# Expert results gathered and added inside the next stage's schedule, and a feed-forward with gate and up products one tile earlier

**Profiler page.** One profiled execution on the slowest core, in us unless ns is written; L12 is line 12 of the kernel. 1 busy time (PEld: TensorE's weight loads), 2 busy tenths in 40 slices (PEclk: granted clock), 3 DMA queues, 4 the chain that ended last, 5 costly groups with the idle time before them and its releaser, 6 DMA issues. The chain is left out here.

```text
span 4695.8 us, 59548 instructions
## 1 busy us (share of the span) xinstructions
PE 3777.1 (80%) x19097; PEld 2612.5 (56%) x19160; DVE 2895.3 (62%) x5364; ACT 1830.4 (39%) x3714; POOL 1566.4 (33%) x1463
## 2 busy tenths in 40 slices
PE   3888977897099999988798189985885888887887
PEld 2555556786078888877687044443553333333555
DVE  5566546555545554446565467777885566664887
ACT  2555543342054555544343044431221355554221
POOL 2655525444654554425443500000001433330000
PEclk8888878999599999989899589987997799998999
DMA  5888901454200000001454300000001454440000
GB/s 133 264 219 251 278 21 68 149 172 132 73 1 1 1 1 1 1 11 64 143 167 149 107 1 1 1 0 14 0 0 35 97 104 84 95 81 13 9 13 14
DMA packets 221649, 348.35 MB, mean 74 GB/s; under 512 B 34632, under 2 KB 126266, under 8 KB 215226
## 3 DMA queue, kind: packets, MB, share of 16 engines
q1 hardware_dynamic: 198714, 260.66, 18.9%
q0 software_dynamic: 22656, 84.24, 7.9%
HBM read 166.29 MB, written 169.87 MB: 72 GB/s over the span
## 5 line engine op out<-in xcount | busy, mean ns | idle before, releaser
L2681 DVE TENSOR_REDUCE ab_nmx<-banks 128x1 f32<-128x512 f32 x512 | 334.8, 686 | 222.7 <-PE banks L2497 221.9
L1628 POOL TENSOR_TENSOR lb_pq<-lb_pq,lb_rr 128x512 f32<-128x512 f32 x192 | 203.6, 1066 | 371.7 <-DVE lb_rr L1524 369.4
L2735 POOL DMA_DIRECT2D ab_kT<-in_ab_ones x4 | 2.1, 534 | 920.9 <-POOLq L2886 920.8
L2623 ACT ACTIVATE ab_pt<-banks 128x512 f32<-128x512 f32 x512 | 273.8, 601 | 89.2 <-PE banks L2507 78.1
L2507 PE MATMUL banks<-ab_qT,ab_kT 49*128 49x512 f32 x512 | 228.9, 493 | 57.0 <-ACT ab_pt L2623 52.1
L1519 DVE TENSOR_REDUCE lb_nmx<-banks 128x2 f32<-128x512 f32 x192 | 132.0, 687 | 219.9 <-PE banks L1255 218.8
L1403 ACT ACTIVATE lb_pq<-banks,lb_nmx 128x256 f32<-128x256 f32 x384 | 178.5, 470 | 225.9 <-DVE lb_nmx L1519 224.3
L2497 PE MATMUL banks<-ab_kT,ab_qT 48*128 48x512 f32 x512 | 236.5, 510 | 29.5 <-DMA ab_kT<-ab_spill 18.8
L2507 PEld LDWEIGHTS banks<-ab_qT,ab_kT 49*128 49x128 f32 x512 | 92.7, 194 | 269.0 <-ACT ab_pt L2623 158.9
L347 ACT ACTIVATE da_pt<-banks 128x512 f32<-128x512 f32 (+1 forms) x384 | 175.0, 536 | 22.3 <-PE banks L265 20.1
L547 POOL TENSOR_TENSOR da_pt<-da_pt,w_da_tri 128x384 f32<-128x384 f32 x128 | 145.5, 1136 | 108.3 <-ACT da_pt L347 108.0
(11 more groups left out here) (546 smaller groups left out, 11328.9 us busy)
## 6 DMA issues: line engine op xcount, KB each, us to landing
moe_xs<-zero SPq DMA_DIRECT2D x71, 512.0 KB, 11.1
moe_ys<-zero SPq DMA_DIRECT2D x71, 512.0 KB, 10.8
moe_a_w_raw<-in_moe_w SPq DMA_DIRECT2D x48, 512.0 KB, 4.6
moe_b_w_raw<-in_moe_w SPq DMA_DIRECT2D x48, 512.0 KB, 4.6
da_spill<-da_hi SPq DMA_DIRECT2D x128, 128.0 KB, 2.4
ab_spill<-ab_hi SPq DMA_DIRECT2D x128, 128.0 KB
da_qT<-da_spill POOLq DMA_DIRECT2D x32, 384.0 KB, 6.1
da_kT<-da_spill POOLq DMA_DIRECT2D x32, 384.0 KB
```

Source lines behind the costliest of these rows:

```text
L1628: nc.gpsimd.tensor_tensor(pq[:, n % RING, :, :], pq[:, n % RING, :, :], bcast(rr[:, n % RING, :], 2, 2 * P), ALU.mult).then_inc(s_p, 1)
L2623: nc.scalar.activation(pt[:, s % RING, :], ps[:, EXP_BANK + s % 3, :], ACT.Exp, scale=AB_D ** -0.5).then_inc(s_e, 1)
L2681: nc.vector.tensor_reduce(nmx[:, g % 2, col:col + 1], ps[:, MAX_BANK + n % 3, :], op=ALU.max, axis=AX.X, negate=True).then_inc(s_mx, 1)
```

**Timings so far.**

| what | value |
|---|---|
| time, median of 3 | 4671.91 us (4664.62 to 4675.45) |
| the profiled execution: its own time, its span | 4697.64 us, 4695.8 us |
| TensorE busy, VectorE busy | 3777.1 us (80%), 2895.3 us (62%) |
| ScalarE busy, GpSimd busy | 1830.4 us (39%), 1566.4 us (33%) |
| weighted additions of expert rows, first to last start | 1165.9 to 1248.2 us, and 2592.8 to 2674.2 us |
| residual additions of the first feed-forward, 32 tiles | first start 3255.9, last 3587.1 us |
| residual additions of the second feed-forward, 32 tiles | first start 4362.1, last 4692.0 us |

**Computes.**

```python
x = x + attn_a_L0(layernorm(x))     # differential attention
x = x + experts(layernorm(x))       # router, 2 of 8 experts per token, and a shared expert
x = x + attn_b_L0(layernorm(x))     # windowed attention and a routed one
x = x + experts(layernorm(x))
x = x + state_space(layernorm(x))   # gated, with a short convolution and a scan
x = x + fp4_ffn(layernorm(x))
x = x + attn_b_L1(layernorm(x))     # full attention
x = x + fp4_ffn(layernorm(x))

# experts, for the parts that matter here
topk_probs, topk_idx = jax.lax.top_k(softmax(flat @ router_w + router_b), 2)
mixed = einsum('ted,te->td', expert_out, weights)     # weights: topk_probs at topk_idx
return shared_out + mixed

# fp4_ffn: fp4_linear rounds both operands in blocks of 16 values to a grid of 8 magnitudes
h = silu(fp4_linear(x, w_gate)) * fp4_linear(x, w_up)
return fp4_linear(h, w_down)
```

**Change tried.** The expert stage ends when its results are stored. A `Choice` holds the places and weights of every token's two rows, outlives the stage, and is handed to the next one, which gathers and adds in its own slots: for batch b from 32 slots (attention) or 18 slots (state space) before the batch's slot 0. Statistics, roots and scales go batch by batch too; in the state space the normalised rows are made by ScalarE in place of VectorE. In the feed-forward, gate and up of tile t+2 are multiplied in step t (before: of tile t+1), VectorE's product comes ahead of the end of the tile before, and the residual enters the bank of the down product as an identity product, so that ScalarE copies the sum to the residual in place of VectorE's addition.

```diff
+class Choice:
+    def gather(self, b, t, k, rows, done):
+        self.core.nc.gpsimd.indirect_dma_start(
+            rows[k][t], None, self.ys[:, :],
+            bass.IndirectOffsetOnAxis(ap=self.place[:, b, t, k:k + 1], axis=0)).then_inc(done, 16)
+    def add(self, b, k, rows):
+        nc, res = self.core.nc, self.core.res
+        for t in range(NT):
+            last = nc.vector.scalar_tensor_tensor(res[:, b, t, :], rows[k][t], self.tw[:, b, t, k:k + 1],
+                                                  res[:, b, t, :], ALU.mult, ALU.add)
+        return last
@@ experts @@
+                for k in range(2):
+                    sp.wait_ge(s_stored[k], 16 * ((UNITS + 1 - k) // 2))
-                for b in range(B):
-                    combine(b)
-                for b in range(B):
-                    gather(b)
@@ routed_attention @@
-    spare = [(-19, "dots", 0), (-15, "rank", 0), (-13, "rank", 1), (-10, "xlo", 0)]
+    spare = [(-24, "add", 0), (-23, "add", 1), (-22, "stats", 0), (-20, "scales", 0), (-19, "dots", 0), (-15, "rank", 0), (-13, "rank", 1), (-10, "xlo", 0)]
-               (15, "back", 0)]
+               (15, "back", 0)] + [(n - 32, "fetch", n) for n in range(TOPK * NT)]
+    roots = [(-21, "root", 0)]
-                std_of_tokens(core, act, s_std)
-                act.wait_ge(s_ssq, 1)
-                nc.scalar.activation(tmp[:, 0, :, :], s2[:, :, :], ACT.Sqrt, bias=core.eps[:, :], scale=1.0)
-                nc.scalar.activation(tmp[:, 1, :, :], s2[:, :, :], ACT.Sqrt, scale=float(C)).then_inc(s_rms, 1)
+                def root(b):
+                    act.wait_ge(s_stats, b + 1)
+                    nc.scalar.activation(core.std[:, b, :], core.mv[:, b, :, 1], ACT.Sqrt, bias=core.eps[:, :], scale=1.0)
+                    nc.scalar.activation(tmp[:, 0, :], tmp[:, 2, :], ACT.Sqrt, bias=core.eps[:, :], scale=1.0)
+                    nc.scalar.activation(tmp[:, 1, :], tmp[:, 2, :], ACT.Sqrt, scale=float(C)).then_inc(s_root, 1)
+                def fetch(b, n):
+                    if n == 0 and b:
+                        pool.wait_ge(s_added, 2 * b)
+                        filled(pool, ("x", b - 1, 1))
+                        pool.wait_ge(s_hn, b)
+                    choice.gather(b, n // TOPK, n % TOPK, fetched, s_fetch)
                 def normal_rows(b):
+                    pool.wait_ge(s_scales, b + 1)
@@ state_space @@
-    vector_table = [(-15, "normal", 0), (-12, "conv", 0), ...
+    vector_table = [(-17, "add", 0), (-15, "scale", 0), (-12, "conv", 0), ...
+    pool_table = [(-18, "fetch", 0)]
+    scalar_table = [(-16, "root", 0), (-15, "normal", 0), (-11, "u", 0), ...
+                def normal(b, i):
+                    act.wait_ge(s_shift, b + 1)
+                    if b:
+                        filled(act, ("x", b - 1, KC - 1))
+                    for t in range(NT):
+                        last = nc.scalar.activation(core.xn[:, t, :], core.res[:, b, t, :], ACT.Identity,
+                                                    bias=shift[:, t:t + 1], scale=core.rstd[:, b, t:t + 1])
+                    last.then_inc(s_xn, 1)
+                def add(b, i):
+                    dve.wait_ge(s_fetch, 16 * TOPK * NT * (b + 1))
+                    for k in range(TOPK):
+                        dve.drain()
+                        choice.add(b, k, fetched).then_inc(s_added, 1)
+                    dve.drain()
+                    token_stats(core, dve, b)
+                    dve.drain().then_inc(s_stats, 1)
@@ fp4_ffn, TensorE @@
                 def step(t, k):
-                    if there(t, 1):
-                        gate_up(t + 1, 1 - k)
+                    if not first(t):
+                        pe.wait_ge(s_res, t)
+                    nc.tensor.matmul(ps[:, 7, 0:C], core.ident[:, :], res[:, t, :], start=True, stop=False)
+                    if there(t, 2):
+                        turn_x(t + 2, k)
                     pe.wait_ge(s_q, t + 3)
...
                     last.then_inc(s_hTp, 1)
                     if there(t, 2):
-                        turn_x(t + 2, k)
+                        gate_up(t + 2, k)
                     pe.wait_ge(s_hT, t + 1)
-                    if not first(t):
-                        pe.wait_ge(s_res, t)
                     for m in range(F4_IC):
                         last = nc.tensor.matmul(ps[:, 7, 0:C], hT[:, k, m, :], w["f4_dT"][:, m, :],
-                                                start=(m == 0), stop=(m == F4_IC - 1))
+                                                start=False, stop=(m == F4_IC - 1))
@@ fp4_ffn, ScalarE @@
                 def step(t, k):
-                    if there(t, 1):
-                        silu(t + 1, 1 - k)
+                    if there(t, 3):
+                        normalised(t + 3, 1 - k)
+                    if there(t, 2):
+                        copy_x(t + 2, k)
                     act.wait_ge(s_hTp, t + 1)
...
-                    if there(t, 3):
-                        normalised(t + 3, 1 - k)
                     if there(t, 2):
-                        copy_x(t + 2, k)
+                        silu(t + 2, k)
+                    act.wait_ge(s_y, t + 1)
+                    nc.scalar.copy(res[:, t, :], ps[:, 7, 0:C]).then_inc(s_res, 1)
@@ fp4_ffn, VectorE @@
                 def finish(t):
-                    dve.wait_ge(s_y, t + 1)
-                    nc.vector.tensor_tensor(res[:, t, :], ps[:, 7, 0:C], res[:, t, :], ALU.add).then_inc(s_res, 1)
                     if store:
                         return
-                    dve.drain()
+                    dve.wait_ge(s_res, t + 1)
                     nc.vector.bn_stats(core.stats[:, 0, :], res[:, t, :])
...
+                    if there(t, 1):
+                        product(t + 1, 1 - k)
                     if there(t, -1):
                         finish(t - 1)
-                    if there(t, 1):
-                        product(t + 1, 1 - k)
```

More of the change, by code:

```diff
@@ L601, with __init__, experts @@
 ROWS = SPARE + SPARES * UNIT
-def experts(core, w, a, tag, load_next=None, shared_first=B):
+class Choice:
+    def __init__(self, core, w, space, tag):
+        self.core, self.ys = core, w["moe_ys"]
+        self.place = space.enter_context(core.nc.sbuf_tensor(f"{tag}_place", [P, B, NT, TOPK], U32))
+        self.tw = space.enter_context(core.nc.sbuf_tensor(f"{tag}_tw", [P, B, NT, TOPK], F32))
+    def gather(self, b, t, k, rows, done):
[8 more added lines that the diff above has]
+        return last
+def experts(core, w, a, tag, choice, load_next=None, shared_first=B):
     nc, ps = core.nc, core.ps
@@ L675, in experts @@
         s_stored = [sem(f"stored{k}") for k in range(2)]
-        s_gather = [sem(f"gather{k}") for k in range(2)]
         per_batch = 16 * NT * TOPK
@@ L1033, in take @@
                         dve.drain().then_inc(s_ysb, 1)
-                def combine(b):
-                    dve.wait_ge(s_gather[b % 2], per_batch * (b // 2 + 1))
-                    for k in range(TOPK):
-                        dve.drain()
[L1039 to L1046, removed]
                 nc.vector.memset(before[:, 0, :], 0.0)
@@ L1097, in scatter @@
                                 xr[slot(i)][:, t, :], None).then_inc(s_scatter[b % 2], 16)
[L1099 to L1110, removed]
                 for i in range(-2, N):
@@ L1159, in spread @@
         return slots
-    odd, vector_jobs, pool_jobs = spread(table), spread(spare), spread(fill_in)
+    odd, vector_jobs, pool_jobs, scalar_jobs = spread(table), spread(spare), spread(fill_in), spread(roots)
     place = {}
@@ L1185, in routed_attention @@
         xl, hn, (hn_hi, hn_lo) = sb("xl", [P, NT, C]), core.xn, pair("hn", [P, NT, C])
+        fetched = [[x[:, t, :] for t in range(NT)] for x in (xl, hn)]
         raw = core.xnT
@@ L1200, in routed_attention @@
         s_wl = [sem(f"wl{i}") for i in range(3)]
-        s_std, s_ssq, s_rms, s_ready, s_ml, s_whi, s_wlo, s_wh = (
-            sem(n) for n in ("std", "ssq", "rms", "ready", "ml", "whi", "wlo", "wh"))
+        s_fetch, s_added, s_stats, s_root, s_scales, s_ready, s_ml, s_whi, s_wlo, s_wh = (
+            sem(n) for n in ("fetch", "added", "stats", "root", "scales", "ready", "ml", "whi", "wlo", "wh"))
         s_dots, s_row, s_prow, s_rank, s_hot, s_back, s_xl, s_raw, s_xhi, s_xlo, s_hnhi, s_hn = (
@@ L1504, in _ @@
                         heavy_out((s - 9) // 6)
+                    for kind, b, i in scalar_jobs.get(s, ()):
+                        root(b)
                     if 0 <= s + 2 < NS:
@@ L1548, in empty, with add, stats, scales @@
                             token_stats(core, dve, b)
+                def add(b, k):
+                    if k == 0:
+                        dve.wait_ge(s_fetch, 16 * TOPK * NT * (b + 1))
+                    dve.drain()
+                    choice.add(b, k, fetched).then_inc(s_added, 1)
+                def stats(b):
+                    dve.drain()
```

(94 more changed lines are left out.)

24 lines of the change are left out of this document (8 added, 16 removed).

**Forecast.** It saw only gathers and additions running around both expert layers, with TensorE idle for 110 us before the state space. Terms: -70 - 72 + 12 + 15 - 47 = -162 us, 4672 to 4510 us, range 4460 to 4570.

**Outcome.** New time over old: 0.965, so faster.

| | before | after |
|---|---|---|
| time, median of 4 | 4668.26 us (4664.32 to 4675.45) | 4503.09 us (4498.41 to 4518.29) |
| ratio, 95% interval | | 0.965 (0.9623 to 0.9677) |
| the profiled execution: its own time, its span | 4697.64 us, 4695.8 us | 4518.29 us, 4516.5 us |

The account below looks back on a forecast made before the run.

Parts of the forecast that it names:

- The feed-forward: Both feed-forward stages: a tile falls from 10.6 to 9.9 us, 0.75 us times 62, minus 47 us.
- The joints: After each expert layer only the first batch's fetch stays: first minus 72 with 2 taken back, second minus 72 us.
- the start of the attention's block up to its scaling of a weight: First joint: the block's start was put at about 9 us as before, ahead of the 2.8 us scaling.
- landing, sums, statistics, root and scales: First joint, after eight gathers: 9 us for landing, sums and statistics, then 4 us for root and scales.
- 1189 us: First joint: time near which the attention's first normalised rows would begin, against 1263.7 us before.
- from the stored results to the first transposes: Second joint, ahead of the state space: about 28 us against some 100 before, minus 72 us.
- The work hidden in the attention: Inside the attention: plus 12 us, as ScalarE loads a root table and the exponential's again in every batch.
- The work hidden in the state space: Inside the state space: plus 15 us, from 5 us more VectorE work per batch of 60, partly exposed.
- VectorE's own loop: Feed-forward: would fall to 9.4 us a tile without the 0.42 us addition and the waits for normalised rows.
- the 0.6 us wait for ScalarE's copy: Feed-forward: TensorE's wait per tile for the copied result, which with a 0.5 us identity product makes 9.75 us.

**Why the prediction was right in its sum, and which of its terms were wrong.**

The kernel went from 4668.26 to 4503.09 us. The main cause: before the change nothing but gathers and additions ran for eight batches behind each expert stage, with TensorE idle; after it only the first batch stands there, and TensorE idles 39.3 us ahead of the state space where it idled 110.0. With the old order put back at one joint alone, and the old stage behind it, the kernel took 4573.63 us (first joint, 70.5 us more) and 4531.97 us (second, 29 us more: 64 us lost at the joint, 36.6 won back inside the state space). The feed-forward is the second cause: with the old one put back the kernel took 4561.07 us (58 us). The three undone parts add up to 157.5 us of the 165; the other 8 us are less than the spread of the single runs (11 to 21 us), and were not looked for further.

**The joints (forecast -70 and -72 us): right in kind, 5 us too small and 8 us too large.** With the old code put back they took 136.0 and 109.4 us where the changed kernel takes 60.9 and 45.4, so the gains are 75 and 64 us. At the first, the start of the attention's block up to its scaling of a weight was taken as 9 us, the length it had with all roots in it, and took 5.8 without them; landing, sums, statistics, root and scales took 9.8 us, not 13. Besides, the prediction's own terms end at 1189 us, which is 74.7 us ahead of 1263.7 and not the 72 it wrote. Against these stands that it measured the old joint in an execution where that was 7.8 us too long, so part of the nearness is luck.

At the second, 28 us were forecast from the stored results to the first transposes. In the kernel with the old second joint the first gather started 3.6 us after SyncE had issued the last store (2473.54 us):

```profile
2477.17 1.00 POOL L1131 DMA_INDIRECT moe_b_xr<-moe_ys,moe_b_place  x1 [19.04 <-DMA moe_ys<-moe_b_y]
```

In the changed kernel it started 15.7 us after it:

```profile
2473.60 0.40 SPq L767 DMA_DIRECT2D moe_ys<-moe_b_y  x1
...
2486.12 0.54 SPq L2892 DMA_DIRECT2D w_f_wd<-in_f_wd  x1
...
2489.34 1.00 POOL L615 DMA_INDIRECT mb_xi<-moe_ys,moe_b_place  x1 [31.02 <-SPq L1798]
```

Between them SyncE issues the 17 weight loads of the coming stages, and only then does the expert stage's block end. Before the change these loads ran beside the gathers; now the first gather stands behind them. With the landing of the last store taken as 3.6 us, 34 us remain up to the first transposes (2477.2 to 2511.4). This term of about 6 us was not in the prediction. Issuing the loads elsewhere was not tried.

**The work hidden in the attention (forecast +12 us): wrong, it costs 0.9 us.** The step was that ScalarE's loads of function tables (a root's and the exponential's again in every batch) and the in-order additions would hold TensorE up. Over 690 us in the middle of the attention, busy PE, PEld, DVE, ACT and POOL were, before the change:

```profile
1303.00:1993.00 690.00, 680.47 (x4248) 561.95 (x4304) 357.61 (x831) 356.83 (x1060) 363.17 (x322) 1.00 0.00 1
```

and after it:

```profile
1210.00:1900.00 690.00, 679.60 (x4243) 560.61 (x4299) 396.42 (x1006) 379.13 (x1094) 410.46 (x371) 1.00 0.04 11
```

VectorE does 39 us more, ScalarE 22, GpSimd 47, and TensorE loses 0.9. Why the added pieces never reach TensorE was not isolated; the likely reason is that the other engines run some slots ahead of it there. The table loads among it, of which the stretch of the kernel before has none:

```profile
L1490 ACT ACT_TABLE_LOAD x7 | 9.0, 1283 | 0.2
L1399 ACT ACT_TABLE_LOAD x7 | 9.0, 1283 | 0.1
```

The Trainium skill, in "ScalarE: Activation LUTs", section What ACT_TABLE_LOAD costs, puts the load itself at about 1283 ns, and at 2.66 us with a drain, for every change of set. The trace agrees on the 1283 ns; the whole of both changes in every batch is not seen in the length of the attention.

**The work hidden in the state space (forecast +15 us): right in kind, but less than half of the 36 us it costs.** The prediction had 5 us more VectorE work per batch, of which 15 us in eight batches would be exposed. Over seven batches VectorE was busy 324.5 us against 294.4, 4.3 us more per batch, and the stage went from 395.6 to 431.4 us, 5.1 us more per batch. The step that failed is the exposure: VectorE's busy share of 79% was read as room. What counts is where in VectorE's order the work stands. One batch of the changed kernel (DVE L2043 is the second scan, L622 the weighted additions, L82 the statistics, L2055 the first operation after the scans; PE L1882 turns the gated result mb_gz, which VectorE makes from them):

```profile
2667.09 1.20 DVE L2043 TENSOR_TENSOR_SCAN mb_bs<-mb_dA,w_mb_rb 128x512 f32<-128x512 f32 x1
2668.36 3.43 DVE L622 SCALAR_TENSOR_TENSOR residual<-mb_xi,moe_b_tw,residual 128x256 f32<-128x256 f32 x8
2671.89 1.41 DVE L82 BATCH_NORM_STATS2 bn_stats<-residual 128x6 f32<-128x256 f32 x4
...
2674.20 0.69 DVE L2055 TENSOR_TENSOR mb_fw<-mb_fw,mb_dA 128x512 f32<-128x512 f32 x1 [0.21 <-issue]
...
2678.84 1.09 PE L1882 MATMUL banks<-ident,mb_gz 128*128 128x128 f32 x4 [7.04 <-DVE mb_gz L2121]
```

and the same place before the change:

```profile
2886.54 1.20 DVE L1988 TENSOR_TENSOR_SCAN mb_bs<-mb_dA,w_mb_rb 128x512 f32<-128x512 f32 x1
2887.86 0.69 DVE L2000 TENSOR_TENSOR mb_fw<-mb_fw,mb_dA 128x512 f32<-128x512 f32 x1
...
2892.51 0.63 PE L1853 MATMUL banks<-ident,mb_gz 128*128 128x128 f32 x4 [1.30 <-DVE mb_gz L2066]
```

The sums and the statistics of the next batch stand in one piece, 5.9 us from scan to L2055 where it was 0.1, ahead of what TensorE waits for, and its wait there grew from 1.3 to 7.0 us. What TensorE waited for, in 240 us of the changed kernel (total, times, longest):

```profile
PE banks L1882 <- DVE mb_gz L2121: 26.1, 3, 10.4
PE banks L1882 <- ACT mb_ut L1947: 5.2, 4, 1.3
```

and before the change, over 240 us as well:

```profile
PE banks L1816 <- DVE residual L2027: 5.9, 4, 1.5
PE banks L1853 <- DVE mb_gz L2066: 5.5, 4, 1.6
PE banks L1853 <- ACT mb_ut L1918: 5.2, 4, 1.3
```

TensorE's waits for ScalarE stayed as they were (5.2 us); so did VectorE's (51.1 us over seven batches for the convolution inputs, 53.6 before), although ScalarE itself now waits for the statistics.

Without the weighted additions of seven batches the stage was 18.2 us shorter (2.6 of 3.4 us per batch), and the kernel took 4478.62 us. In that run the stage was still 18 us longer than the old one (413.2 against 394.8), while VectorE was busy only 6.7 us more, and in the same place 2.6 us lay between scan and next operation: the statistics. With the normalisation moved back from ScalarE to VectorE, where it stands behind the making of mb_gz, VectorE was busy 8.4 us more over the seven batches and the stage no longer (431.6 us, the kernel 4501.35 us). That the place in the order is the cause is read from these traces; no run moved the same work to another place.

**The feed-forward (forecast 9.9 us a tile and -47 us): right in kind, too small.** With the old feed-forward put back the kernel was 58 us slower. By ScalarE's copies of the hidden values a tile of the old kernel took 10.8 us in both stages (335.6 and 333.3 us / 31). The changed one took 10.2 us in the first stage (317.1 / 31) and 9.5 in the last (293.9 / 31). One number was forecast for two stages that have different limits. In the first, VectorE's own loop is the limit, with statistics in it (in 250 us of the changed kernel it waited for no other engine), and only the taken-away addition counts: with the residual on VectorE again that stage was back at 335.7 us. In the last, VectorE had 34.3 us of waits for normalised rows and 10.9 for gates, before the change:

```profile
DVE f4b_sc L2109 <- ACT f4b_both L2320: 34.3, 30, 2.3
...
DVE f4b_both L2370 <- ACT f4b_sg L2329: 10.9, 8, 4.2
```

and the new order takes most of them away. There TensorE becomes the limit, as forecast: nothing but the 0.6 us wait for ScalarE's copy is left to it, 24 times in the 230 us from 4250 us of the changed kernel:

```profile
PE banks L2358 <- ACT residual L2414: 15.4, 24, 0.6
```

Its tile came out at 9.5 us instead of 9.75, although the identity product kept it busy 0.7 us a tile and not 0.5 (22.1 us in 32 tiles), since its own work got shorter than it was before: its waits shrank from 52 us in 300 to 15 us in 230, the granted clock went from 0.96 to 1.00 (all of it at the 2.4 GHz level), and the mean of a down product from 429 to 380 ns. The forecast 9.4 us for VectorE's own loop does not follow from its rows either: 10.6 less the 0.42 us addition and 1.1 us of waiting a tile is 9.1.

So the sum was right because the misses cancelled, which is luck: the attention (11 us), the feed-forward (11) and the first joint (5) came out better than forecast, the state space (21) and the second joint (8) worse.

**What to carry to other kernels.**

Work that stood alone between two stages, with TensorE idle, was nearly free inside a stage where TensorE is 99% busy (0.9 us for all of it) and gave back 36.6 us in one with TensorE 93% and VectorE 79% busy. The busy share of the engine that takes the work did not tell this. In the second stage 5.9 us a batch stood ahead of what TensorE waits for, and 5.1 us a batch showed up in the length, while 1.2 us a batch of other work on the same engine, behind that place, cost nothing. Before such a move, ask of the receiving stage which operation's end the fullest engine waits for, and whether the new work comes before it in its engine's order. Ask, too, what else stands between the last store and the first job of the next stage: it ran beside the old work and is exposed once that is gone. When one edit serves two stages, cost it in each by that stage's own limit.

**What the runs showed of the hardware that was not expected.**

An unchanged piece of program had different idle time for which the profile shows no releaser. In the profiled execution of the kernel before, TensorE's idle time with nothing to wait for in 165 us of the second expert stage was (total, times, longest)

```profile
PE banks L138 <- issue: 18.6, 12, 5.6
```

and in the kernel with the old second joint, in 161 us of the same piece of that stage,

```profile
PE banks L138 <- issue: 9.2, 2, 5.6
```

From the last query copy to the last expert sum this stage took 549.3 us in the former and 538.7 to 541.1 us in all seven later traces, and the joints, where VectorE showed 14.2 us of the same kind of idle time at its additions and the runs with an old joint none, were 7 to 8 us longer. Together this is some 25 of the 29 us by which that execution stood above the median of its kernel. What causes it was not isolated; it made what was expected of the first joint, when the old code was put back, 8 us too large.

The full attention between the two feed-forwards, which no run changed, varied with the granted clock: from the last hidden copy of the first to the first of the last it took 790.2 us at 0.85 in the changed kernel's trace, 779.1 us at 0.86 with the residual on VectorE, 770.6 us at 0.87 in the kernel before and 766.5 us at 0.88 without the additions, and TensorE was busy 651, 641, 633 and 626 us of it. So an execution differs from another of nearly the same kernel by up to 24 us in a stage that was not touched, and stages have to be compared by their own marks.

At the first joint a gathering of 128 rows of 1 KB held GpSimd for 0.95 us and came every 1.25 us, and the last of eight was added 1.9 us after its issue had ended (at the second joint 2.1 us).
